# Loading the mask rows later in each step of the second layer's attention

## The chip, the cores and the metric

The kernel runs on one core of a Trainium2 chip. Its time is the device time of one launch in microseconds (us). The profile is one execution of the whole program, read instruction by instruction; positions in it are us from the start of its span. The engines are PE (matmuls; PEld is its weight load), DVE, ACT, POOL and SP, which here only starts DMAs and waits for semaphores.

## The reference

Two layers, each a cross attention and a mixture-of-experts feed-forward. The change touches only the second layer's attention, which in short is this, for each of 8 batches and 16 heads of width 64:

```python
q = layernorm(latents) @ Wq          # 512 queries
k, v = kv_input @ Wk, kv_input @ Wv  # 1024 keys: 512 of the context, 512 of the latents
s = q @ k.T * SCALE                  # masked keys get a large negative bias
p = softmax(s)                       # max over the keys, exp, sum
out += (p @ v) @ Wo
```

The mask covers the 512 context keys of a batch (`mask_BxS2_bf1`); the other 512 keys are always valid.

## The kernel before

The attention of layer 1 is `layer1_pairs` (from line 1648). It works in 64 steps (`NSTEP`), one pair of heads of one batch each, after a prologue step with number -1. Step g finishes the attention of pair g and at the same time prepares pair g+1. What each engine does in a step, and in which order, stands in the table `WHOLE` (line 1533), one row for even steps and one for odd ones. All engines walk through the same row and take from it what is theirs:

- Q, KK, VV: projections of pair g+1 (PE, lines 1829, 1796 and 1836). ACT copies the results out as a high part (`QH`, `KH`) and counts semaphore `q_hi` or `k_hi`; DVE makes the low part (`QL`, `KL`).
- S0 to S7: scores of pair g+1 with queries on the partitions, only for their maxima (PE L1848). S0 to S3 cover the context keys; DVE adds the mask row held in `masked` and takes the maximum (L1976), two instructions per unit, one for each head. S4 to S7 need no mask (L1981). N combines the maxima (L1986).
- M, ST0 to ST7: the maxima are turned into a row block `QM`; then PE computes scores of pair g again, with keys on the partitions, in four terms (L1871). The first term multiplies `KM`, whose second row per head is the mask bias, by `QM`. ACT takes the exponential (L1936), POOL sums (L2032), PE multiplies by V (PV, L1805).
- den, r, O, YY: denominators, reciprocals, output projection.

Score units and projections take turns in three PSUM slots (`SLOTS = 3`, `slot_of`). `slot_free` on PE waits until the unit that held the slot before has been read. In an even step ST3 takes the slot of S0, S3 that of S1, S4 that of S2.

`KM` and `masked` exist twice; index j is the parity of the pair. For each step SP starts three DMAs that count the semaphore `mask_in[j]`: two rows of 4 KB into `KM[j]` and one transfer of 256 KB that writes one row of 512 biases to all 128 partitions of `masked[j]`. Two instructions wait for them: DVE before S0 of the same step (L1968), and PE before ST0 of the next step. SP's one queue of DMAs also carries the weights `W` (1.5 MB, in even steps, L1750 and L1755) and, in the middle of a batch (offset 2 of its second half), the keys' input `kv` of the next batch (2 MB, L1752).

Of the kernel before, what the change touches and what calls it, by code (L numbers as in the profile page):

```python
# [6 lines left out]
P = 128  # L7
B, S, D = 8, 512, 256
# [16 lines left out]
H1, HD1 = 16, 64  # L25
INNER = H1 * HD1
KEYS = 2 * S
NKT = KEYS // P
# [13 lines left out]
F32 = mybir.dt.float32  # L42
# [1511 lines left out]
def split(u):  # L1554

    kind = u.rstrip("0123456789")
    return kind, int(u[len(kind):] or 0)


def present(kind, st):  # L1560

    if not isinstance(st.g, int):
        return True
    if st.g == -1:
        return kind in ("Q", "KK", "VV", "S", "N")
    if kind in ("den", "r", "YY"):
        return st.g > 0
    if kind in ("Q", "KK", "VV", "S", "N"):
        return st.g < NSTEP - 1
    return st.g < NSTEP  # L1570
# [5 lines left out]
def order(st):  # L1576
    units = PROLOGUE if isinstance(st.g, int) and st.g == -1 else WHOLE[st.parity]
    return [split(u) for u in units if present(split(u)[0], st)]
# [34 lines left out]
def use(st, kind):  # L1613

    if isinstance(st.g, int) and st.g == -1:
        before = 0
    elif isinstance(st.g, int) and st.g == 0:
        before = 1
    elif isinstance(st.g, int) and st.g == NSTEP:
        before = 3 * NSTEP - 1  # L1620
    else:
        before = 3 * st.g
    return before + bank_uses(st).index(kind) + 1


def for_steps(eng, emit, unroll_halves=False):

    emit(Step(-1, 1, None))
    emit(Step(0, 0, 0, 0, 0, 0))

    def four(b, h):
        for off in range(1, 5):
            emit(Step(8 * b + 4 * h + off, off % 2, 4 * b + 2 * h + off // 2, b, h, off))

    with eng.Fori(0, B - 1) as b:
        if unroll_halves:
            four(b, 0)
            four(b, 1)
        else:
            with eng.Fori(0, 2) as h:  # L1640
                four(b, h)
    four(B - 1, 0)
    for off in range(1, 4):
        emit(Step(NSTEP - 4 + off, off % 2, NSTEP // 2 - 2 + off // 2, B - 1, 1, off))
    emit(Step(NSTEP, 0, NSTEP // 2, B - 1, 1, 4))


def layer1_pairs(nc, io, res, ident, kv_d, wsp, mb):

    with ExitStack() as ctx:  # L1650
# [6 lines left out]
        KH, KL, KM = ([sb(f"d_{n}{j}", [P, KEYS], F32R) for j in range(2)] for n in ("KH", "KL", "KM"))  # L1657
        QH, QL = ([sb(f"d_{n}{j}", [P, S], F32R) for j in range(2)] for n in ("QH", "QL"))
        QM = sb("d_QM", [P, S], F32R)
        masked = [sb(f"d_masked{j}", [P, S]) for j in range(2)]  # L1660
# [24 lines left out]
        mask_in = [sem(f"d_mask_in{k}") for k in range(2)]  # L1685
# [3 lines left out]
        MAXES = 3 * TPB + 1  # L1689
# [11 lines left out]
        def pair(st):  # L1701

            if isinstance(st.g, int) and st.g == -1:
                return 0, 0, 0
            return (st.parity + 1) % 2, st.g + 1, st.by2 + (1 if st.parity else 0)

        with nc.Block() as block:
            @block.sync
            def _(sp):
                sp.dma_start(kv[:, :, :, :].bitcast(F32), kv_d[0]).then_inc(kv_in, 16)  # L1710
                sp.dma_start(W[0][:, :, :, :, :].bitcast(F32), wsp[0]).then_inc(w_in[0], 16)

                sp.wait_ge(set_up, SET_UP)
                for j in range(2):
                    for h in range(2):
                        sp.dma_start(KM[j][h * HD1:h * HD1 + 1, :].bitcast(F32), onerow[:, :].bitcast(F32)
                                     ).then_inc(set_rows, 16)
                sp.wait_ge(set_rows, 4 * 16)
                sp.dma_start(W[1][:, :, :, :, :].bitcast(F32), wsp[1]).then_inc(w_in[1], 16)
                sp.dma_start(Wo[:, :, :], io["wo1"]).then_inc(wo_in, 16)  # L1720

                def emit(st):
                    j, gp, by2 = pair(st)
                    first = isinstance(st.g, int) and st.g == -1
                    if "KK" in (kind for kind, _ in order(st)):
                        if first or st.off == 0:
                            bb = 0
                        elif st.batch_half == 1 and st.off >= 3:
                            bb = st.b + 1
                        else:  # L1730
                            bb = st.b
                        if not first and not (isinstance(st.g, int) and st.g == 0):
                            sp.wait_ge(st_done, NKT * st.g)
                        for h in range(2):
                            sp.dma_start(KM[j][h * HD1 + 1:h * HD1 + 2, :].bitcast(F32),
                                         mb[bass.ds(bb, 1), :]).then_inc(mask_in[j], 16)
                        if not first and not (isinstance(st.g, int) and st.g == 0):
                            sp.wait_ge(max_done, MAXES * st.g)
                        sp.dma_start(masked[j][:, :], mb[bass.ds(bb, 1), 0:S].rearrange("o n -> (o n)"
                                     ).partition_broadcast(P)).then_inc(mask_in[j], 16)  # L1740
                    for what, _ in order(st):
                        if what == "KK" and not first and not st.parity:
                            sp.wait_ge(kk_done, gp + 1)
                            sp.wait_ge(bank_done, use(st, "Q"))
                            if st.off:

                                k = 1 if st.off == 2 else 0
                                nq = (2 * st.batch_half + (3 if st.off == 2 else 4)) % NQUAD
                                if not (isinstance(st.g, int) and st.g >= NSTEP - 4):
                                    sp.dma_start(W[k][:, :, :, :, :].bitcast(F32), wsp[nq]).then_inc(w_in[k], 16)  # L1750
                                if st.batch_half == 1 and st.off == 2 and not isinstance(st.b, int):
                                    sp.dma_start(kv[:, :, :, :].bitcast(F32), kv_d[bass.ds(st.b + 1, 1)].rearrange(  # L1752
                                        "b p a c n -> (b p) a c n")).then_inc(kv_in, 16)
                            else:
                                sp.dma_start(W[0][:, :, :, :, :].bitcast(F32), wsp[2]).then_inc(w_in[0], 16)  # L1755
                for_steps(sp, emit, unroll_halves=True)

            @block.tensor
# [368 lines left out]
```

## Time and profile before

| what | value |
|---|---|
| median of 3 runs | 3545.06 us (3544.59 to 3545.73) |
| time of the profiled execution | 3545.06 us |
| its span | 3543.5 us |
| PE busy | 3194.0 us, 90% |
| DVE busy | 2048.6 us, 58% |
| POOL busy | 1609.9 us, 45% |
| ACT busy | 1267.7 us, 36% |
| 16 DMA queues of SP, share | 12.5% |

Busy time is the sum of an engine's instructions; a share close to 100% in a stretch means that the engine has no room there. The steps of the attention that is changed run from about 1084 us to 2835 us (the first and the last start of L1871).

### The profile page before, as it was taken

What the parts mean: (1) busy time and instruction counts of PE and PEld (TensorE: products, weight loads), DVE (VectorE), ACT (ScalarE), POOL (GpSimd) and SP (SyncE); (2) the same over time, 40 slices, a digit from 0 to 9 for tenths busy, and PEclk for the clock granted to TensorE, in tenths of its full rate; (3) what the DMA queues carried; (4) which work ended last, traced back from release to release, by engine and by line L of the source; (5) the groups of instructions that cost most, each with busy time, mean ns of one, the idle gap of its engine ahead of it and who ended that gap; (6) DMA issues with size and microseconds to landing.
All of it is one profiled execution on the core that took longest, in us unless ns stands there. A gap on an engine that the chain in (4) does not pass through costs nothing. (4 is left out here: it accounts for less than half of the span.)

```text
span 3543.5 us, 56159 instructions
## 1 busy us (share of the span) xinstructions
PE 3194.0 (90%) x17981; PEld 2294.0 (65%) x17982; DVE 2048.6 (58%) x4478; ACT 1267.7 (36%) x1778; POOL 1609.9 (45%) x929
## 2 busy tenths in 40 slices
PE   5875999999439999999999999999999966699988
PEld 4655888888425666666666666666666655577766
DVE  5656555555555666666766667666676653122235
ACT  2332333333234444444444444444444432122222
POOL 4002333333304665666656666556665635500037
PEclk7995999999769999999999999999999958899999
DMA  4000000000471010110101101011010031321223
GB/s 109 1 1 9 14 13 9 13 12 6 151 266 47 31 69 30 65 45 30 68 28 67 45 30 68 27 68 45 30 68 28 7 106 59 133 77 62 63 70 109
DMA packets 89978, 192.94 MB, mean 54 GB/s; under 512 B 12768, under 2 KB 58152, under 8 KB 83760
## 3 DMA queue, kind: packets, MB, share of 16 engines
q1 hardware_dynamic: 73856, 152.84, 12.5%
q0 software_dynamic: 11392, 27.36, 2.5%
q10 hardware_dynamic: 4656, 11.80, 1.0%
q8 instruction: 40, 0.66, 0.1%
q14 instruction: 34, 0.28, 0.0%
HBM read 137.60 MB, written 54.30 MB: 54 GB/s over the span
## 5 line engine op out<-in xcount | busy, mean ns | idle before, releaser
L2032 POOL TENSOR_TENSOR d_acc<-d_acc,d_pr 128x1024 f32<-128x1024 f32 x384 | 938.4, 2444 | 90.9 <-ACT d_pr L1936 60.5
L1936 ACT ACTIVATE d_pr<-d_p 128x1024 f32<-128x1024 f32 x512 | 487.4, 1026 | 235.8 <-PE d_p L1871 235.4
L1805 PE MATMUL d_pO<-d_pr,d_V 128*64 128x512 f32 x2048 | 473.0, 599 | 0.0
L2032 POOL TENSOR_TENSOR d_acc<-d_pr 128x1024 f32<-128x1024 f32 x64 | 153.5, 2399 | 619.8 <-ACT d_pr L1936 619.8
L1981 DVE TENSOR_REDUCE d_nm<-d_p 128x2 f32<-128x1024 f32 x256 | 304.5, 1221 | 95.1 <-PE d_p L1848 95.1
L1976 DVE CUSTOM_DVE_ANT_0 d_biased<-d_p,d_masked 128x512 f32<-128x512 f32 x512 | 330.6, 688 | 32.0 <-issue 32.0
L909 POOL TENSOR_TENSOR e_hs<-e_hf,e_hs 128x512 fp32r<-128x512 f32 x136 | 175.7, 1292 | 365.2 <-ACT e_hs L886 365.2
L1805 PEld LDWEIGHTS d_pO<-d_pr,d_V 128*64 128x64 f32 x2048 | 135.4, 136 | 261.4 <-issue 235.0
L939 DVE SCALAR_TENSOR_TENSOR res<-e_pY,m_Wt,res 128x256 f32<-128x256 f32 x544 | 225.7, 477 | 45.7 <-PE e_pY L847 44.9
L1992 DVE RECIPROCAL d_rb<-d_rb 128x128 f32<-128x128 f32 x256 | 224.6, 919 | 8.6 <-ACT d_rb L1929 8.6
L847 PEld LDWEIGHTS e_pY<-e_Wd,e_hs 128*128 128x128 f32 x1632 | 213.5, 191 | 13.7 <-POOL e_hs L909 2.2
L847 PE MATMUL e_pY<-e_Wd,e_hs 128*128 128x256 f32 x1632 | 217.2, 283 | 2.6 <-POOL e_hs L909 2.6
L930 DVE TENSOR_TENSOR e_hf<-e_sl,e_pU 128x512 f32<-128x512 f32 x136 | 93.7, 689 | 216.1 <-ACT e_sl L883 216.1
L831 PE MATMUL e_pG<-m_XH,e_Wgu 128*128 128x512 f32 x816 | 212.2, 395 | 4.2 <-issue 4.2
L1848 PE MATMUL d_p<-d_KH,d_QH 64*128 64x512 f32 x1024 | 208.4, 443 | 5.2 <-DVE d_nm L1976 2.5
L1848 PEld LDWEIGHTS d_p<-d_KH,d_QH 64*128 64x128 f32 x1024 | 89.0, 184 | 190.2 <-issue 127.9
L1871 PE MATMUL d_p<-d_QM,d_KM 64*128 64x512 f32 x1024 | 208.7, 402 | 0.0
L831 PE MATMUL e_pU<-m_XH,e_Wgu 128*128 128x512 f32 x816 | 208.3, 391 | 0.0
L1921 ACT COPY d_V<-d_p 128x1024 f32<-128x1024 f32 x64 | 64.8, 1012 | 400.2 <-PE d_p L1836 400.2
L1871 PE MATMUL d_p<-d_QH,d_KL 64*128 64x512 f32 x1024 | 202.3, 390 | 0.0
L1871 PE MATMUL d_p<-d_QL,d_KH 64*128 64x512 f32 x1024 | 201.8, 389 | 0.0
L1871 PE MATMUL d_p<-d_QH,d_KH 64*128 64x512 f32 x1024 | 201.7, 388 | 0.0
(288 smaller groups left out, 5621.8 us busy)
## 6 DMA issues: line engine op xcount, KB each, us to landing
d_W<-w_split SPq DMA_DIRECT2D x32, 1536.0 KB, 6.4
kv_split<-c_ys SPq DMA_DIRECT2D x16, 1024.0 KB, 6.4
d_kv<-kv_split SPq DMA_DIRECT2D x8, 2048.0 KB, 10.6
d_masked<-mask_bias SPq DMA_DIRECT2D x64, 256.0 KB
x_slots<-m_zeros SPq DMA_DIRECT2D x1, 9088.0 KB, 29.8
b_x<-x_slots SPq DMA_DIRECT2D x71, 128.0 KB, 2.0
y_slots<-b_y SPq DMA_DIRECT2D x71, 128.0 KB, 1.7
w_split<-c_wq POOLq DMA_DIRECT2D x4, 1536.0 KB, 8.3
```

Source lines behind the costliest of these rows:

```text
L831: last = pe.matmul(out[u % 2][0:fw, :], lhsT, XH[:, xp, k, n * S:(n + 1) * S], start=start, stop=(k == DC - 1 and (wp, xp) == PASSES[-1]))
L847: last = pe.matmul(pY[n % 2][:, t, :], hs[0:fw, u % 2, hp, t * P:(t + 1) * P], Wd[j][0:fw, wp, f, :], start=(f == 0 and m == 0 and t % 2 = ...
L909: pool.tensor_tensor(hs[0:fw, u % 2, LO, :], hf[0:fw, u % 2, :], hs[0:fw, u % 2, HI, :].bitcast(F32), ALU.subtract).then_inc(lo_done, 1)
L939: dve.scalar_tensor_tensor(res[:, tile, :], pY[n % 2][:, t, :], Wt[:, tile, bass.ds(e + column, 1)], res[:, tile, :], ALU.mult, ALU.add).t ...
L1805: last = pe.matmul(pO[own[h], :], V[vb][:, s, par * P + h * HD1:par * P + (h + 1) * HD1], pr[:, s % PT, h, :], start=(s == 0), stop=(s == ...
L1848: last = pe.matmul(out[:, h, :], QH[j][own[h], qt * P:(qt + 1) * P], KH[j][own[h], m * S:(m + 1) * S], start=True, stop=True)
L1871: last = pe.matmul(out[:, h, :], k_[own[h], s * P:(s + 1) * P], q_[own[h], :], start=(i == 0), stop=(i == len(terms) - 1))
L1936: act.activation(pr[:, n % PT, :, :], slot(st, what, n)[:, :, :], ACT.Exp).then_inc(exp_done, 1)
L1976: dve.tensor_tensor_reduce(biased[:, h, :], out[:, h, :], masked[j][:, :], -1.0, MASKED, ALU.add, ALU.min, nm2[:, j, h * TPB + qt, m:m + 1 ...
L1981: dve.tensor_reduce(both, out[:, :, :], AX.X, ALU.max, negate=True).then_inc(max_done, 1)
L1992: dve.reciprocal(rb[:, quarter], rb[:, quarter]).then_inc(r_done, 1)
L2032: pool.tensor_tensor(acc[:, q, :, :], a, pr[:, s % PT, :, :], ALU.add).then_inc(acc_done, 1)
```

## The change

Before, SP starts the three mask DMAs at the head of a step, when the scores ST of the step before are done (`st_done`) and, for `masked`, the maxima of the step before (`max_done`). After, they stand in the walk through the step's units, at the unit Q, and wait for `q_hi` (ACT has copied this step's Q); the wait for `max_done` keeps its value, written differently. The transfers, their number and their destinations are the same, and so are the waits of PE and DVE.

```diff
-                    if "KK" in (kind for kind, _ in order(st)):
-                        if first or st.off == 0:
...
-                        if not first and not (isinstance(st.g, int) and st.g == 0):
-                            sp.wait_ge(st_done, NKT * st.g)
-                        for h in range(2):
-                            sp.dma_start(KM[j][h * HD1 + 1:h * HD1 + 2, :].bitcast(F32),
-                                         mb[bass.ds(bb, 1), :]).then_inc(mask_in[j], 16)
-                        if not first and not (isinstance(st.g, int) and st.g == 0):
-                            sp.wait_ge(max_done, MAXES * st.g)
-                        sp.dma_start(masked[j][:, :], mb[bass.ds(bb, 1), 0:S].rearrange("o n -> (o n)"
-                                     ).partition_broadcast(P)).then_inc(mask_in[j], 16)
                     for what, _ in order(st):
+                        if what == "Q":
...
+                            sp.wait_ge(q_hi, gp + 1)
+                            for h in range(2):
+                                sp.dma_start(KM[j][h * HD1 + 1:h * HD1 + 2, :].bitcast(F32),
+                                             mb[bass.ds(bb, 1), :]).then_inc(mask_in[j], 16)
+                            if not first and not (isinstance(st.g, int) and st.g == 0):
+                                sp.wait_ge(max_done, MAXES * gp - MAXES)
+                            sp.dma_start(masked[j][:, :], mb[bass.ds(bb, 1), 0:S].rearrange("o n -> (o n)"
+                                         ).partition_broadcast(P)).then_inc(mask_in[j], 16)
                         if what == "KK" and not first and not st.parity:
                             sp.wait_ge(kk_done, gp + 1)
                             sp.wait_ge(bank_done, use(st, "Q"))
```

The branch for KK, which starts the loads of `W` and `kv`, is unchanged. In the row of even steps KK stands ahead of Q ("M KK Q ST0 ..."), in that of odd steps behind it ("Q KK M ..."). SP's own order in the loop, before the change, for an odd step, the even step behind it, and the next odd one (`d_KM1`, `d_masked1` are written in even steps, `d_KM0`, `d_masked0` in odd ones; ISA and REGISTER_ALU rows belong to waits and addresses):

```order
L1735 DMA d_KM0<-mask_bias 1x1024 x2
L1738 REGISTER_ALU
L1739 DMA d_masked0<-mask_bias 128x512
L1733 ISA
L1735 DMA d_KM1<-mask_bias 1x1024 x2
L1738 REGISTER_ALU
L1739 DMA d_masked1<-mask_bias 128x512
L1743 REGISTER_ALU
L1744 ISA
L1750 DMA d_W1<-w_split 128x3072
L1733 ISA
L1735 DMA d_KM0<-mask_bias 1x1024 x2
```

In the changed kernel SP has this in the same place:

```order
L1736 DMA d_KM0<-mask_bias 1x1024 x2
L1739 ISA
L1740 DMA d_masked0<-mask_bias 128x512
L1743 REGISTER_ALU
L1744 ISA
L1750 DMA d_W1<-w_split 128x3072
L1736 DMA d_KM1<-mask_bias 1x1024 x2
L1739 ISA
L1740 DMA d_masked1<-mask_bias 128x512
L1734 REGISTER_ALU
L1736 DMA d_KM0<-mask_bias 1x1024 x2
```

In even steps the weight load has moved from behind the three mask DMAs to ahead of them. The order of PE, DVE, ACT and POOL is the same in both kernels.

## Rows read from the trace of the kernel before

**Rows 1.** Windows of the attention: us, busy of the engines, granted clock, DMA
```profile
1090.00:2840.00 1750.00, 1745.16 (x10708) 1114.36 (x10710) 1182.17 (x2316) 751.17 (x884) 1080.93 (x445) 1.00 0.12 44
```
**Rows 2.** Timeline of SP: start, us, engine, line, instruction
```profile
1042.84 0.42 SPq L1711 DMA_DIRECT2D d_W<-w_split  x1
1046.39 2.56 SPq L1716 DMA_DIRECT2D d_KM<-d_onerow  x4
...
1415.22 0.35 SPq L1750 DMA_DIRECT2D d_W<-w_split  x1
1429.23 0.60 SPq L1735 DMA_DIRECT2D d_KM<-mask_bias  x2
1430.01 0.36 SPq L1739 DMA_DIRECT2D d_masked<-mask_bias  x1
...
1470.68 0.35 SPq L1750 DMA_DIRECT2D d_W<-w_split  x1
1471.24 0.33 SPq L1752 DMA_DIRECT2D d_kv<-kv_split  x1
```
**Rows 3.** DMA issues by line: size of one, median us to landing
```profile
d_W<-w_split SPq DMA_DIRECT2D x32, 1536.0 KB, 6.4
...
d_kv<-kv_split SPq DMA_DIRECT2D x8, 2048.0 KB, 10.6
...
d_Wo<-in_wo_dram SPq DMA_DIRECT2D x1, 1024.0 KB, 8.5
```
**Rows 4.** Source lines 1716 (the four rows of 4 KB) and 1711 (W): landing
```profile
DMA to landing us min/median/max: 6.3/6.5/7.0
...
DMA to landing us min/median/max: 11.2/11.2/11.2
```
**Rows 5.** Timeline of PE in an even step
```profile
1421.07 0.40 PE L1871 MATMUL d_p<-d_QM,d_KM 64*128 64x512 f32 x2
...
1421.99 0.40 PE L1848 MATMUL d_p<-d_KH,d_QH 64*128 64x512 f32 x2
```
**Rows 6.** Timelines of ACT and DVE in the same even step
```profile
1415.23 0.60 ACT L1915 ACTIVATE d_QH<-d_pm 128x512 fp32r<-128x512 f32 x1 [0.27 <-PE d_pm L1796]
...
1418.55 0.06 DVE L1975 MEMSET d_turn<- 128x1 f32 x1 [1.74 <-PE d_p L1848]
...
1419.83 0.08 DVE L1976 DVE_READ_ACCUMULATOR2_ANT d_nm<- 128x1 f32 x1
```
**Rows 7.** Windows around DMA traffic, columns as in rows 1
```profile
1416.20:1421.30 5.10, 5.05 (x35) 2.62 (x32) 3.21 (x14) 2.86 (x3) 2.67 (x2) 1.00 0.83 308
...
1430.95:1432.95 2.00, 2.00 (x12) 0.45 (x8) 1.97 (x2) 0.00 (x0) 1.92 (x2) 1.00 0.55 131
1432.95:1434.00 1.05, 1.05 (x8) 0.66 (x7) 0.72 (x2) 0.59 (x1) 1.05 (x1) 1.00 0.00 0
1054.80:1063.30 8.50, 8.50 (x45) 7.41 (x44) 1.91 (x2) 1.75 (x3) 0.00 (x0) 0.82 0.87 334
1063.30:1064.80 1.50, 1.50 (x15) 1.50 (x14) 0.00 (x0) 0.88 (x1) 0.00 (x0) 1.00 0.79 228
```
**Rows 8.** Timeline of DVE in an odd step
```profile
1436.88 1.01 DVE L1986 TENSOR_TENSOR d_nm<-d_nm 128x8 fp32r<-128x8 f32 x1
...
1444.83 0.06 DVE L1975 MEMSET d_turn<- 128x1 f32 x1 [2.84 <-PE d_p L1848]
```
**Rows 9.** Windows in which the granted clock fell, columns as in rows 1
```profile
78.00:80.26 2.26, 0.00 (x1) 0.00 (x0) 2.19 (x5) 0.63 (x1) 2.26 (x2) 1.00 0.00 0
...
81.60:85.00 3.40, 3.40 (x9) 2.41 (x8) 2.92 (x5) 0.63 (x1) 0.83 (x1) 0.50 0.00 0
...
2821.70:2824.10 2.40, 0.08 (x1) 0.00 (x1) 2.28 (x3) 0.00 (x0) 2.25 (x1) 1.00 0.00 0
...
2825.90:2829.30 3.40, 3.40 (x16) 1.92 (x14) 1.67 (x2) 0.86 (x2) 0.00 (x0) 0.50 0.01 2
1076.40:1081.70 5.30, 5.30 (x15) 4.33 (x16) 0.00 (x0) 0.59 (x1) 0.00 (x0) 0.50 0.00 0
```

More of the change, by code:

```diff
@@ L1724, in emit @@
                     first = isinstance(st.g, int) and st.g == -1
-                    if "KK" in (kind for kind, _ in order(st)):
-                        if first or st.off == 0:
[L1727 to L1731, printed above, removed]
-                        if not first and not (isinstance(st.g, int) and st.g == 0):
-                            sp.wait_ge(st_done, NKT * st.g)
-                        for h in range(2):
-                            sp.dma_start(KM[j][h * HD1 + 1:h * HD1 + 2, :].bitcast(F32),
-                                         mb[bass.ds(bb, 1), :]).then_inc(mask_in[j], 16)
-                        if not first and not (isinstance(st.g, int) and st.g == 0):
-                            sp.wait_ge(max_done, MAXES * st.g)
-                        sp.dma_start(masked[j][:, :], mb[bass.ds(bb, 1), 0:S].rearrange("o n -> (o n)"
-                                     ).partition_broadcast(P)).then_inc(mask_in[j], 16)
-                    for what, _ in order(st):
+                    for what, _ in order(st):
+                        if what == "Q":
+                            if first or st.off == 0:
+                                bb = 0
+                            elif st.batch_half == 1 and st.off >= 3:
+                                bb = st.b + 1
+                            else:
+                                bb = st.b
+                            sp.wait_ge(q_hi, gp + 1)
[6 more added lines that the diff above has]
+                                         ).partition_broadcast(P)).then_inc(mask_in[j], 16)
                         if what == "KK" and not first and not st.parity:
```

## The prediction, made before the changed kernel ran

> **What bounds the kernel now.** I first read the page for its busy shares and then cut out the stretch that the change can reach. Between 1090 and 2840 us PE is busy 1745.16 of 1750.00 us at the full granted clock, against 1182 us for DVE, 1081 us for POOL and 751 us for ACT [rows 1]. So PE sets the pace of all steps, it has 5 us of idle time in all, and whatever makes PE wait there is added to the time nearly whole. Nothing on another engine can be won back: a gain is bounded by those 5 us.
>
> Next I read SP's timeline. In an even step it starts the load of W at 1415.22; the masks of the following steps start at 1429.23 and 1430.01, long before the step that needs them [rows 2]. So before the change the mask costs nothing. The question is when it lands after the change, and what PE has to wait for then. That needs three things: the place of the first use, the time of a mask transfer by itself, and its time behind another one.
>
> **First use.** In the even step ACT's copy of Q runs from 1415.23 to 1415.83, and DVE begins with S0, the first reader of the mask, at 1418.55, as soon as PE has delivered it [rows 6]. That is 2.7 us between the release of the new wait and the use. DVE has read S0 at 1419.91 (1419.83 + 0.08), 1.36 us after it began [rows 6]. PE takes that slot for ST3 at 1421.07 and the slot of S1 for S3 at 1421.99 [rows 5]. In an odd step DVE's N ends at 1437.89 (1436.88 + 1.01), which is what the masks' last wait asks for there, and S0 is begun at 1444.83: 6.9 us [rows 8].
>
> **A mask transfer by itself.** It was issued at 1430.01 [rows 2]; its bytes flow in the window 1430.95 to 1432.95 and none after that [rows 7]. The semaphore lags the bytes a little: W was issued at 1415.22 and lands after 6.4 us, at 1421.62 [rows 2, 3], and its bytes stop by 1421.30 [rows 7], a lag of 0.3. So the mask lands 1432.95 + 0.3 - 1430.01 = 3.2 us after its issue. From the first KM row to the issue of masked are another 0.78 us (1429.23 to 1430.01).
>
> **Behind another transfer.** All these DMAs go through SP's one queue. At 1042.84 W was issued behind kv, and from 1046.39 four rows of 4 KB each [rows 2]. These tiny transfers took 6.3 to 7.0 us to land [rows 4], twice what 256 KB take alone, so they stood behind the megabytes. A second place sizes it: W and Wo (2.5 MB, 2.62 million bytes) were issued at 1054.80 and 1055.17, and two full sets of mask DMAs behind them. The windows show 334 x 8.5 + 228 x 1.5 = 3.18 million bytes up to 1064.80 [rows 7]. Wo landed at 1055.17 + 8.5 = 1063.7 [rows 3], and with the lag of 0.3 the two sets at 1065.1, so one set adds 0.7 to 0.8 us to the landing of what is ahead of it. I take 0.8.
>
> The Trainium skill, DMA: Bandwidth & Descriptors, section "Queues, rings and completion order", says that the descriptors of one ring are begun in order but that a later transfer may finish ahead of an earlier one. This trace agrees on a small scale: the first tiny row was issued at 1046.39 and landed by 1053.4 (7.0 us), while W, issued ahead of it at 1042.84, landed at 1054.0 (11.2 us) [rows 2, 4]. By that the mask might land up to 0.6 us before W instead of 0.8 after it, and 30 steps would cost 1.4 us less each, 42 us in all.
>
> **The change part by part.** The number of DMAs, their sizes and all work on PE, DVE, ACT and POOL stay. The start moves from 14 us and more ahead of the use to 2.7 us ahead of it, and in even steps it moves behind the load of W, whose own start is unchanged (after KK and Q).
>
> (a) Odd steps, 32 and the prologue: masks issued from 1437.9, masked at the latest 0.8 later, landed by 1437.9 + 0.8 + 3.2 = 1441.9. S0 is begun at 1444.83, so 2.9 us are left: 0. In the prologue the masks stand behind W and Wo in either kernel, and land when these are done: 0. What PE needs of KM is wanted only in the next step: 0.
>
> (b) Even steps with a load of W but none of kv. Of the 32 loads of W two stand ahead of the steps (L1711, L1719), which leaves 30; of the 8 of kv one does (L1710), so 7 steps load both [rows 3] and 23 only W. The mask lands at 1421.62 + 0.8 = 1422.4 instead of being there at 1418.55. DVE has read S0 at 1422.4 + 1.36 = 1423.8, and PE resumes with ST3 at about 1423.9: it has been idle 2.8 us, since everything behind ST3 waits with it in its queue (S3, den, PV2 and on). ST3 then takes 0.92 (1421.99 - 1421.07) to 1424.8, but S1, which DVE reads in 1.28 more (1419.83 - 1418.55, as S0), frees its slot only at 1425.1. S3 starts at 1425.1 instead of 1421.99: 3.1 us late. Behind S3 PE has den and four PV matmul pairs before S4 asks for the next slot, in which DVE catches up, so nothing is added. Nor is anything won back, as PE has no idle time in the rest of the step [rows 1]. 23 x 3.1 = 71.3 us. Bounds: 1.7 us with the mask 0.6 ahead of W, 4.1 us with it 1.8 behind.
>
> (c) Even steps with W and kv: kv is issued at 1471.24, 0.56 after W at 1470.68 [rows 2], and lands 10.6 later [rows 3], at 1481.8; the mask at 1482.6. Measured from W's start that is 11.9 us instead of 7.2 (1422.4 - 1415.22) in (b), so S3 is 3.1 + 4.7 or 4.8 = 7.9 us late, and PE idle for 7.6 us. 7 x 7.9 = 55.3 us.
>
> (d) Two even steps near the end without a load: masked issued at 1415.83 + 0.8 = 1416.7, landed at 1419.9, 2.5 us earlier than in (b): 0.6 us each, 1.2 us.
>
> (e) The clock. In this trace PE's granted clock fell from 2.4 to 1.2 GHz after idle spells of 2.26 us (78.00 to 80.26) and of 2.4 us (2821.70 to 2824.10); the low stretches lasted 3.4 us each, 81.60 to 85.00 and 2825.90 to 2829.30, with PE busy throughout [rows 9]. In such a stretch PE does half its work: 1.7 us lost. With a new idle spell of 2.8 us in (b) I expect the same, but two cases don't tell that every spell does it; I take 8 in 10: 23 x 0.8 x 1.7 = 31.3 us. In (c) it surely falls during 7.6 us of idle time, and after a long spell of little work it came back only after 5.3 us of work (1076.40 to 1081.70) [rows 9], 2.65 us lost; between 1.7 and 2.65 I take 2.1: 7 x 2.1 = 14.7 us. Ends of this term: 12 us (only the long spells) and 23 x 2.65 + 7 x 2.65 = 79.5 us.
>
> Sum: 71.3 + 55.3 + 1.2 + 31.3 + 14.7 = 173.8 us. The profiled execution took 3545.06 us (span 3543.5), the same as the median, so the forecast is 3545.1 + 173.8 = **3719 us**.
>
> **The rivals.**
> - The wait is there, but the clock stays up in (b), since a spell of 2.8 us may fall where it does no harm: 3545.1 + 127.8 + 7 x 1.7 = 3685 us. For it: only two spells of such length bear on it. Against: both fell. With the mask also ahead of W (1.4 us less in 30 steps, 42 us) it is 3643 us.
> - The queue holds nothing up: the 256 KB share the engines with W and land 3.2 us after their issue. Then every even step is as in (d): 32 x 0.6 = 19 us, 3564 us. Against it stand the tiny rows with 6.3 us and more.
> - Not slower: the mask transfer is shorter by itself than I read from the window and passes W. The point from which it decides is a landing 0.6 us earlier than in (d), at 1419.3, that is 2.6 us after its issue at 1416.7: up to then the slots absorb it (DVE has read S0 before PE wants the slot at 1421.07). It costs 0 in all steps then: 3545 us. Against it: bytes still flowed 2.9 us after the issue. The Trainium skill, DMA: Bandwidth & Descriptors, section "Anatomy of one DMA", gives about 2.0 us and the bytes at 436 GB/s, an estimate of 2.6 us for 256 KB, which would just reach this point; the rows' 3.2 us go against it.
> - Dearer: landing 1 us later than I take and the clock low for 5.3 us each time: 23 x (4.1 + 2.65) + 7 x (8.9 + 2.65) + 1 = 237 us, 3782 us.
> - That the change doesn't do what it says can be put aside: SP's new order is in the section on the change.
>
> **How the numbers follow.** My forecast 0.63 (3719), clock up in (b) 0.21 (3643 to 3685), dearer 0.05, no hold-up in the queue 0.06, not slower 0.05. The range 3630 to 3765 holds the first two cases and their bounds. A difference under 0.2% (7 us) can't be told from no change here. Slower by more: 0.95; within: 0.04; faster: 0.01, since only 5 us of idle time could be won.
>
> **What would show it.** In the changed trace, DVE's first L1976 of an even step should begin about 7.3 us after SP's L1750, and 11.9 us where kv is loaded, with an idle spell before it; PE should show idle spells of 2.8 and 7.6 us ahead of L1871 in those 30 steps and no new ones in odd steps; and the granted clock of 1090 to 2840 should no longer be 1.00. PE idle before ST0 of a step, or a masked transfer landing within 3 us of W's start, would show the prediction wrong; an unchanged PE share would show it wrong at the root.

## The result, and the profile after

The changed kernel takes 3733.14 us (median of 4 runs, 3724.88 to 3734.24), the kernel before 3544.82 us: a ratio of 1.0525, 95% interval 1.0508 to 1.0544. It is slower by 188 us. The profiled execution took 3740.06 us (span 3738.4), 195 us more than the profiled one of before; where times of steps are compared below, it is against these 195 us.

The windows of the attention, each as in [rows 1] (length, busy us of PE, PEld, DVE, ACT, POOL, granted clock, DMA share, GB/s), and below them three windows in which the clock was low:

```profile
1090.00:3030.00 1940.00, 1816.71 (x10674) 1135.96 (x10676) 1182.50 (x2328) 748.35 (x882) 1071.85 (x442) 0.95 0.11 40
1149.10:1152.50 3.40, 3.40 (x12) 1.05 (x10) 2.87 (x14) 1.23 (x2) 1.46 (x1) 0.50 0.00 0
1640.60:1647.40 6.80, 6.01 (x20) 2.61 (x22) 4.57 (x23) 1.61 (x2) 2.59 (x2) 0.50 0.00 0
1268.60:1278.80 10.20, 4.86 (x16) 2.25 (x18) 5.20 (x24) 1.43 (x2) 1.48 (x1) 0.50 0.27 113
```

The stretch is 190 us longer than the one of [rows 1]. PE is busy for 1817 us instead of 1745, for the same matmuls (the counts differ by what falls at the windows' edges), and idle for 123 us instead of 5; the clock is 0.95 instead of 1.00. DVE, ACT and POOL do the same work as before. So the time went into idle PE and slow PE, and nowhere else. From one copy of Q (L1915) to the next, an odd step takes 33.6 us in both kernels, while an even one went from 21.85 us to 27.4 (mean of 22) with W alone and to 31.9 (mean of 7) with kv.

The timelines of SP, DVE and PE in one even step with W (start, length, engine, line, instruction, and in brackets the idle time before it and what ended it):

```profile
1139.64 0.35 SPq L1750 DMA_DIRECT2D d_W<-w_split  x1
1140.27 0.60 SPq L1736 DMA_DIRECT2D d_KM<-mask_bias  x2
1141.05 0.36 SPq L1740 DMA_DIRECT2D d_masked<-mask_bias  x1
...
1146.89 0.06 DVE L1975 MEMSET d_turn<- 128x1 f32 x1 [5.67 <-DMA d_masked<-mask_bias]
...
1145.14 0.50 PE L1848 MATMUL d_p<-d_KH,d_QH 64*128 64x512 f32 x2
1148.31 0.50 PE L1871 MATMUL d_p<-d_QM,d_KM 64*128 64x512 f32 x2 [2.67 <-DVE d_nm L1976]
```

DVE now begins S0 7.25 us after W's start (3.3 in [rows 2, 6]), and the trace names the mask's DMA as what it waited for. PE began ST3 5.85 us after W's start in [rows 2, 5]; now it is 8.67 us, after 2.67 us of idle time ahead of it, which DVE's reading of S0 ended. Where kv is loaded too:

```profile
1260.49 0.35 SPq L1750 DMA_DIRECT2D d_W<-w_split  x1
1261.06 0.34 SPq L1752 DMA_DIRECT2D d_kv<-kv_split  x1
1261.85 0.60 SPq L1736 DMA_DIRECT2D d_KM<-mask_bias  x2
1262.64 0.36 SPq L1740 DMA_DIRECT2D d_masked<-mask_bias  x1
...
1272.53 0.06 DVE L1975 MEMSET d_turn<- 128x1 f32 x1 [10.45 <-DMA d_masked<-mask_bias]
...
1273.94 0.79 PE L1871 MATMUL d_p<-d_QM,d_KM 64*128 64x512 f32 x2 [7.44 <-DVE d_nm L1976]
```

12.0 us from W's start to S0, 7.44 us of idle PE. The view of waits for the whole stretch has the sums of both waits (who waited for whom, us, times, longest):

```profile
DVE d_turn L1975 <- DMA d_masked<-mask_bias: 197.7, 28, 10.6
...
PE d_p L1871 <- DVE d_nm L1976: 118.3, 30, 7.6
```

30 waits of PE, one for each step with a load of W, and together nearly all of its 123 us of idle time.

### The profile page after: what moved, and what is told of

It is laid out like the page before. It is cut to its first block and busy times, and to the rows that moved or that the text cites. A ratio compares the mean times of both kernels' runs of the same rounds, so it can differ in the third digit from the quotient of the medians.

```text
span 3738.4 us, 56130 instructions
## 1 busy us (share of the span) xinstructions
PE 3267.2 (87%) x17981; PEld 2314.5 (62%) x17982; DVE 2046.4 (55%) x4478; ACT 1267.6 (34%) x1778; POOL 1606.4 (43%) x929
## 3 DMA queue, kind: packets, MB, share of 16 engines
q10 hardware_dynamic: 4656, 11.80, 0.9%
## 5 line engine op out<-in xcount | busy, mean ns | idle before, releaser
L1805 PE MATMUL d_pO<-d_pr,d_V 128*64 128x512 f32 x2048 | 493.3, 620 | 0.0
L1805 PEld LDWEIGHTS d_pO<-d_pr,d_V 128*64 128x64 f32 x2048 | 143.6, 144 | 293.9 <-issue 250.4
L1871 PE MATMUL d_p<-d_QM,d_KM 64*128 64x512 f32 x1024 | 217.9, 420 | 118.3 <-DVE d_nm L1976 118.3
L1975 DVE MEMSET d_turn<- 128x1 f32 x512 | 30.2, 59 | 404.0 <-PE d_p L1848 200.6
```

What stands on the lines that cost most here:

```text
L1805: last = pe.matmul(pO[own[h], :], V[vb][:, s, par * P + h * HD1:par * P + (h + 1) * HD1], pr[:, s % PT, h, :], start=(s == 0), stop=(s == ...
L1871: last = pe.matmul(out[:, h, :], k_[own[h], s * P:(s + 1) * P], q_[own[h], :], start=(i == 0), stop=(i == len(terms) - 1))
```

## The experiments

The theory to be tested: the mask lands late because it stands behind W and kv; PE then waits for the slot of S0; and the idle spell brings the clock down. The rivals were that the late start alone costs, that bandwidth and not order makes the mask late, and that what goes beyond PE's wait is something other than the clock.

### Undone in even steps (e2)

```diff
-                    for what, _ in order(st):
-                        if what == "Q":
+                    if "KK" in (kind for kind, _ in order(st)) and not st.parity:
+                        ...                       # masks at the head, waits as before the change
+                    for what, _ in order(st):
+                        if what == "Q" and st.parity:
```

> The change undone in even steps only: there the masks start at the head of the step as in the kernel before; in odd steps they still wait for Q's copy. My theory prices odd steps at 0 (mask landed 2.9 us ahead of S0): 3545 us, within 5 us of the kernel before. Rival (the late start costs in odd steps too, hidden in my sum by the clock term, up to 1 us in each of 32): 3560 to 3577 us.

Measured: 3545.59 us, ratio 1.0002 (0.9992 to 1.0012).

```profile
1090.00:2840.00 1750.00, 1744.92 (x10700) 1113.59 (x10698) 1183.62 (x2321) 751.09 (x884) 1079.66 (x444) 1.00 0.12 44
```

PE is as busy as in [rows 1]. The late start costs nothing in the 32 odd steps, to within some 4 us in all; all of the loss is in the even ones.

### W behind the masks (e1)

```diff
-                    for what, _ in order(st):
+                    for what, _ in sorted(order(st), key=lambda u: u[0] == "KK"):
```

> The changed kernel, but in even steps SP starts the load of W (and kv) behind the three mask DMAs of the same step, no longer ahead of them; the masks still wait for Q's copy. Queue theory (the mask lands late because it stands behind W and kv in SP's queue): the mask lands 3.2 us after its issue, S3 of an even step comes 0.6 us late, 32 x 0.6 = 19 us, no clock loss: 3564 us. Rival (the late start behind Q's copy is what costs, whatever is ahead of it): near the changed kernel, 3733 us. Rival (the mask shares the engines with W's bytes in whichever order): also above 3650 us.

Measured: 3624.95 us, ratio 1.022 (1.0203 to 1.0237). 108 us of the loss are gone, so what stands ahead of the mask is its main part. But 79 us are left where I expected 19: PE idles 1.7 us on average in the steps with W alone, and the clock fell in 3 of these 22 and in 4 of the 7 with kv. The SP and DVE timelines of a step, and the DMA windows of it:

```profile
1140.14 0.55 SPq L1736 DMA_DIRECT2D d_KM<-mask_bias  x2
1140.88 0.36 SPq L1740 DMA_DIRECT2D d_masked<-mask_bias  x1
1141.37 0.35 SPq L1750 DMA_DIRECT2D d_W<-w_split  x1
...
1145.68 0.06 DVE L1975 MEMSET d_turn<- 128x1 f32 x1 [4.57 <-PE d_p L1848]
...
1140.90:1142.70 1.80, 1.77 (x16) 1.13 (x12) 0.20 (x1) 1.80 (x3) 0.00 (x0) 1.00 0.24 76
1142.70:1145.20 2.50, 2.48 (x12) 0.85 (x12) 0.00 (x0) 0.89 (x1) 2.36 (x1) 1.00 0.96 274
```

S0 begins 4.8 us after the mask's issue, where 3.2 us and a little for DVE's start were expected, and the engines of the DMAs are full (0.96) from 1142.70 on, with W's bytes, which were issued 0.5 us behind the mask. Being ahead in the queue did not keep the mask's bytes together: by the trace's records of single transfers the last of its 128 pieces of 2 KB ends 4.2 us after the issue here, and 2.9 us after it in the odd step behind, where no W follows. The line names PE as what ended the wait. That it was the mask is read from these records and from the next kernel, which differs only in W's start and names the mask.

### W behind the landing of the masks (e6)

```diff
                             sp.wait_ge(bank_done, use(st, "Q"))
+                            sp.wait_ge(mask_in[j], 48 * by2 + 48)
```

on top of e1's edit.

> As e1 (W and kv behind the masks in even steps), but SP also waits until the masks have landed before it starts W. e1 cost 79 us where I expected 19; its masks landed 5.6 to 6.5 us after Q's copy began, against 4.2 to 4.9 in steps with no other transfer, so W's bytes slowed them though they were issued behind. If that is all, the masks land at 4.2 to 4.9 now in every even step, S3 is 0.2 to 0.9 us late, the clock stays up, and W, landing some 11 us after Q's copy, is still early for the next step: 3545 + 32 x 0.6 = 3564 us (3552 to 3577). Rival (e1's 79 us come from elsewhere, the wait for Q's copy itself): 3600 us and more. Rival (W now late for the next odd step): PE idle ahead of L1796 and over 3600 us.

Measured: 3565.82 us, ratio 1.0064 (1.0047 to 1.0081).

```profile
1137.52 0.36 SPq L1740 DMA_DIRECT2D d_masked<-mask_bias  x1
1140.83 0.35 SPq L1751 DMA_DIRECT2D d_W<-w_split  x1
...
1141.03 0.06 DVE L1976 MEMSET d_turn<- 128x1 f32 x1 [3.29 <-DMA d_masked<-mask_bias]
...
1090.00:2860.00 1770.00, 1759.11 (x10688) 1111.65 (x10686) 1179.83 (x2312) 750.65 (x884) 1076.64 (x443) 1.00 0.12 44
```

The mask has landed when SP starts W at 1140.83, 3.3 us after its issue; S0 begins 3.5 us after it, and the clock is 1.00 again. The even steps are 0.7 us longer than before the change (0.86 with kv). So a late start alone costs 21 us, and W's and kv's traffic, ahead of the mask or right behind it, the rest. W itself, landing some 11 us after Q's copy, was not late for anyone.

### The masks through another queue (e3)

```diff
                             act.mul(QH[j][:, :], pm[:, :], SCALE1).then_inc(q_hi, 1)
+                            act.wait_ge(q_hi, gp + 1)
+                            for h in range(2):
+                                act.dma_start(KM[j][...], mb[...]).then_inc(mask_in[j], 16)
+                            act.wait_ge(max_done, MAXES * gp - MAXES)
+                            act.dma_start(masked[j][:, :], ...).then_inc(mask_in[j], 16)
```

and nothing of it on SP.

> The changed kernel with the mask DMAs started by ACT, just behind its copy of Q, so that they go through ACT's queue; W and kv stay on SP's. ACT's program has its halves of a batch written out for this, as SP's has. Queue theory: the mask no longer stands behind W, lands some 3.2 to 4 us after its issue, and even steps lose 0.5 to 1.5 us each (the mask, and ACT's own issue time ahead of the exponentials): 3560 to 3595 us. Rival (it is the engines' bandwidth, not the order in one queue): the mask lands with W all the same, 3700 us and more.

Measured: 3717.4 us, ratio 1.0484 (1.0467 to 1.0502). The rival was right. The page has the masks' bytes on the other queue (q10 moved 11.80 MB before), and the timelines and DMA windows of a step show them no earlier:

```profile
q1 hardware_dynamic: 64384, 135.54, 10.4%
q0 software_dynamic: 11392, 27.36, 2.4%
q10 hardware_dynamic: 14128, 29.10, 2.3%
...
1142.80 0.32 SPq L1734 DMA_DIRECT2D d_W<-w_split  x1
...
1144.16 0.37 ACTq L1914 DMA_DIRECT2D d_masked<-mask_bias  x1
...
1149.91 0.06 DVE L1975 MEMSET d_turn<- 128x1 f32 x1 [5.52 <-DMA d_masked<-mask_bias]
...
1143.70:1147.60 3.90, 3.38 (x24) 1.88 (x22) 0.70 (x2) 2.83 (x3) 0.73 (x1) 1.00 0.95 347
1147.60:1149.40 1.80, 1.80 (x10) 0.47 (x6) 0.00 (x0) 0.02 (x1) 1.72 (x2) 1.00 0.69 273
```

S0 begins 7.1 us after W's start, against 7.25 in the changed kernel, and 5.75 us after the mask's own issue. Over the 22 steps with W alone it is 7.5 us on average in both kernels. With kv it was 12.8 us. The records of single transfers show why: the mask's 128 pieces began 3.5 us after their issue (1147.69), when 113 of W's 128 had begun. What holds the mask up is therefore not SP's queue as such: bytes that were issued earlier on another queue hold it up just as well. "Behind another transfer" was right as an order in time; "in one queue" was not needed for it. The clock was low in 13 of the 22 steps with W alone, for 3.4 us each, and not in 21 as in the changed kernel; the 16 us that this run is faster go with that, and why it fell less often is not shown.

The Trainium skill, DMA: Bandwidth & Descriptors, section "Queues, rings and completion order", says that a DMA engine takes turns between the queues that have work for it, and drains a whole packet of some 9 to 17 descriptors before it turns to the next. That a mask on its own queue passes W does not follow from this, and in this run it did not. How W is cut into such packets no run here shows.

### Half the bytes ahead of the mask (e5)

```diff
-  sp.dma_start(W[k][:, :, :, :, :].bitcast(F32), wsp[nq]).then_inc(w_in[k], 16)
+  sp.dma_start(W[k][:, HI, :, :, :].bitcast(F32), wsp[nq][:, HI]).then_inc(w_in[k], 16)
```

and the same for the load of line 1755.

> The changed kernel, but each of the 30 loads of W inside the steps brings only the high parts (768 KB instead of 1.5 MB; the low parts of the first two loads stay in use, so the outputs differ). My theory: the mask's landing follows W's, which comes about 2.1 us earlier (768 KB at the 370 GB/s of the trace); S3 is 1.0 us late instead of 3.1 in 23 steps, PE idles 0.7 us and the clock stays up; the 7 steps with kv lose 5.8 us and some 2.5 for the clock: 3545 + 23 + 41 + 18 + 1 = 3628 us. Rival (the cost is a fixed one of late masks, not one of the bytes ahead): 3733 us.

The kernel leaves out the low parts of these loads, so its outputs differ. Measured: 3636.72 us, ratio 1.0267 (1.0249 to 1.0284), against 3628 expected.

```profile
1090.00:2920.00 1830.00, 1765.38 (x10634) 1114.87 (x10634) 1176.92 (x2321) 743.45 (x876) 1070.93 (x440) 0.99 0.09 30
```

In the 22 steps with W alone in the loop S0 begins 5.5 us on average after the start of Q's copy instead of 7.5, PE idles 0.9 us instead of 2.9, none of them has a low clock, and they cost 1.5 us instead of 5.5. The price follows the bytes, and it falls by more than the bytes when the idle spell is short.

### PE kept busy while it waits (e4)

```diff
+  if s == 3 and not st.parity and present("Q", st):
+      pe.wait_ge(bank_read, use(st, "Q"))
+      for _ in range(12):
+          pe.matmul(pm[:, :], KH[q][:, 0:P], QH[q][:, :], start=True, stop=True)
```

> The changed kernel with 12 extra matmuls (128x512 into the bank pm, which is free there; their result is written over later) in every even step right ahead of ST3, where PE idles. They take about 2.6 us, which the idle spell of 2.6 to 3.3 us covers in the steps with W alone. My theory: what goes beyond the waits is the clock. With PE kept busy the clock stays up in these 23 steps and only the wait remains, 23 x 3.1; in the 7 steps with kv 4.9 us stay idle, 7 x (7.9 + 2.2); steps without a load lose 2 us each: 3545 + 71 + 71 + 5 = 3692 us. Rival (the rest is not the clock but later waits): 3733 us or more, as the extra matmuls change nothing else.

Measured: 3701.93 us, ratio 1.044 (1.0422 to 1.0457). PE does more and the kernel is 31 us faster than the changed one. The extra matmuls and ST3 behind them:

```profile
1147.48 0.49 PE L1848 MATMUL d_p<-d_KH,d_QH 64*128 64x512 f32 x2
1147.90 3.06 PE L1866 MATMUL d_pm<-d_QH,d_KH 128*128 128x512 f32 x12
1150.89 0.50 PE L1875 MATMUL d_p<-d_QM,d_KM 64*128 64x512 f32 x2
...
1090.00:2980.00 1890.00, 1852.01 (x11008) 1178.05 (x11004) 1177.60 (x2323) 742.59 (x874) 1072.72 (x441) 0.99 0.11 41
```

They take 3.0 us, about as long as the spell (2.9 us on average). The 22 steps with W alone in the loop cost 3.5 us each instead of 5.5, and none has a low clock; the 7 with kv still have one. The 2.0 us between the two are the clock's share of such a step, taken away by itself, and the 3.5 us are what the wait costs alone.

### The same delay without any change of the DMAs (e7, e8)

On the kernel before, with the masks early. Four reciprocals, then two and five:

```diff
                             if n == 0:
                                 dve.wait_ge(mask_in[j], 48 * by2 + 48)
+                                if not st.parity:
+                                    for k in range(4):
+                                        ...               # not in the very first step
+                                            dve.wait_ge(spent, 4 * st.by2 + k)
+                                        dve.reciprocal(waste[:, :], one[:, :]).then_inc(spent, 1)
```

> The kernel before, its masks early as ever, with four reciprocals (128x128, 0.92 us each, into an unused tile) put on DVE right before S0 in the 32 even steps: the same delay of S0's read, some 3.7 us, without any change of the DMAs. My theory: what costs is PE's wait for that slot and the clock behind it, whatever delays DVE: S3 3.0 us late and PE idle 2.7 us in 32 steps, and a clock loss like that of the changed kernel, where 187.7 us at the low clock in 30 steps cost 94 us, of it some 2.7 per step with W alone: 3545 + 32 x (3.0 + 2.7) = 3727 us, 3700 to 3740. Rival (the DMA traffic beside the wait matters, or DVE's later work pays): under 3660 or over 3760 us.

> As e7 with two reciprocals in place of four: S0's read comes 1.9 us late in the 32 even steps. In e7 (3.7 us, PE idle 2.5 us) the 29 steps measured cost 2.8 us for the wait and 1.7 us for the clock each on average, with low stretches of 0, 3.4 or 6.8 us. My theory: the wait part falls by the 1.84 us taken off, to 0.9 us a step, PE idles 0.7 us or less, and a spell that short leaves the clock up: 3545 + 32 x 0.9 = 3574 us, and no low stretch in the steps. Rival (the clock follows every new spell, however short): 3545 + 32 x 2.6 = 3628 us.

> As e7 with five reciprocals: S0's read comes 4.6 us late, PE idles 3.4 us in each of the 32 even steps, as in the longest spells of the changed kernel (3.35 us). My theory: the wait part is 3.7 us a step, and the clock part grows with the spell's length, as between e7 (2.5 us idle, 3.4 us low on average in the steps with W alone) and the changed kernel (2.9 us idle, 4.96 us low): 6 us low or more, 3 us lost: 3545 + 32 x (3.7 + 3.0) = 3759 us (3740 to 3780). Rival (the clock costs the same 1.7 us as in e7): 3718 us.

| reciprocals | measured, us | expected | PE idle per step | low clock per step | cost per step |
|---|---|---|---|---|---|
| 2 | 3580.12 | 3574 | 0.52 | 0 | 1.1 |
| 4 | 3687.59 | 3727 | 2.50 | 3.41 | 4.4 |
| 5 | 3733.59 | 3759 | 3.49 | 4.50 | 5.9 |

(Idle, low clock and cost are means over the 22 even steps with W alone in the loop, in us; the cost is against 21.85 us.) The line of PE that resumes, with four reciprocals:

```profile
1148.50 0.50 PE L1872 MATMUL d_p<-d_QM,d_KM 64*128 64x512 f32 x2 [2.50 <-DVE d_nm L1983]
```

The mechanism is confirmed: a late read of S0 costs most of this with the DMAs untouched, with two reciprocals the clock stays up and the price is the wait alone, with four it jumps. The runs with four and five both missed the ranges that I had set, 3700 to 3740 and 3740 to 3780 us. The clock's part was too high each time, as I had taken it from the changed kernel. Half of the low time, an upper bound since PE was idle in some of it, is 1.7 us a step with four reciprocals, where I had set 2.7, and 2.25 with five, where I had set 3.0. Between the two costs a spell of 2.9 us would come to about 5.0 us, an estimate; the changed kernel paid 5.5, with 4.96 us of low clock. So the clock's part is not a smooth function of the spell's length, and 0.5 us a step is not accounted for by the delay alone.

## Why the prediction came out as it did

The forecast was 3719 us, the range 3630 to 3765; measured are 3733. Step by step:

- **PE has no room, so its waits are added whole.** Right: odd steps kept their 33.6 us, even ones lost all that PE idled, and more.
- **The mask lands 0.8 us behind W.** DVE began S0 7.5 us after W's start on average (7.1 to 7.9); expected 7.3. With kv 12.1; expected 11.9. The landing was right to 0.3 us. The reason given, one queue, was too narrow (e3).
- **(a) Odd steps 0.** Right (e2).
- **(b) 23 steps, 3.1 us of wait.** 22 of them cost 5.51 us each. PE's spell in them was 2.59 to 3.35 us, 2.9 on average, expected 2.8. The clock was low for 4.96 us, and PE was busy in 4.6 of these, which is 2.3 us lost; 3.2 are left for the wait. Alone it costs more: the one of the 22 steps whose clock stayed up took 3.5 us more than before, for 2.88 us of idle PE (its window is shown below), and so did e4's. The 23rd, the first even step of all (W from L1755), cost 2.5 us with 2.0 us of idle PE and the clock up.
- **(c) 7 steps with kv, 7.9 + 2.1 us.** Measured 10.05 us each. Its parts were off and cancelled: PE did 4.8 us of work at the low clock, 2.4 us lost, which leaves 7.6 for the wait.
- **(d) Two steps without a load, 0.6 us.** Of the one that can be read from copy to copy: 22.30 us against 21.73.
- **(e) The clock in (b): the term that was mis-sized.** I took 8 in 10 spells, each with 3.4 us of low clock, 1.36 us a step and 31 us in all. Measured: 21 of 22 spells in the loop brought it down, ten of them for 3.4 us and eleven for 6.8. The 2.3 us a step are 50 us in all, 19 more than forecast (by e4's 2.0 us it is 44, and the wait takes up the rest). Wait and clock of (b) together came to 22 x 5.51 + 2.5 = 123.7 us against 102.6, and these 21 us are the whole difference between 173.8 and 195 us. That the median of 3733 us is only 14 above the forecast is closer than the working was, as the profiled run, which the terms are read from, took 7 us more.

The window of the step whose clock stayed up, the line of PE that belongs to the second window at low clock above, and a window of the kernel before:

```profile
1325.96:1351.29 25.33, 22.34 (x132) 12.38 (x133) 17.62 (x37) 9.43 (x12) 16.16 (x7) 1.00 0.20 73
1641.39 0.79 PE L1871 MATMUL d_p<-d_QM,d_KM 64*128 64x512 f32 x2 [2.65 <-DVE d_nm L1976]
1071.50:1076.40 4.90, 1.59 (x5) 0.61 (x5) 4.72 (x7) 0.00 (x0) 0.00 (x0) 0.50 0.00 0
```

The first two windows at low clock tell the two lengths apart. At 1148.31 PE resumed while the clock was still up; it fell at 1149.1 and was low for 3.4 us. In the second the clock fell at 1640.6, before PE resumed at 1641.4, and it stayed low until 1647.4, for 6.8 us. The same holds in all 21 steps of this kernel: the ten short stretches began after PE had resumed, the eleven long ones 0.5 to 1.0 us before. It is no rule for every kernel: in e7 seven stretches began 0.3 to 0.4 us before PE resumed and lasted only 3.4 us. The pair 1076.40 to 1081.70 of [rows 9], 5.3 us at low clock after work had begun, was of the second kind, as the clock was low ahead of it too (0.50 from 1071.50 on), and I had used it only for (c) and for the ends of the range.

The rival "no hold-up in the queue" (3564 us) fell with the 7.25 us from W's start to S0, but its price was right: e6, where nothing holds the mask up, took 3565.8 us. "Not slower" fell with it: by itself the mask needs 3.3 us and the steps lose 0.7 us. The 2.6 us that the prediction sets beside it rest on figures that the Trainium skill, DMA: Bandwidth & Descriptors, section "Anatomy of one DMA", gives for transfers started by GpSimd; this one is started by SP, and the 3.3 us decide. "The clock stays up" (3643 to 3685 us) fell with the windows at 0.50. "Dearer" (3782 us) fell with the landing, 7.5 us to S0 and not 8.3, though its 5.3 us of low clock each time came near the 4.96 measured.

## What to carry to other kernels

A small transfer that is needed soon is priced by what was issued just ahead of it, on either of the two queues tried, and just behind it, not by its size alone. In this kernel from its issue to its use 256 KB took 3.5 us alone, 4.8 with 1.5 MB right behind it, and 5.8 with these ahead. If such a transfer can't start early, hold the big one back until it has landed. When a wait on the bound engine is priced, look at the granted clock too: a spell of 2.5 to 3 us on PE cost 4.4 to 5.5 us here, one of 0.5 us cost 1.1 and one of 0.9 us 1.5, with the clock up.

## What the runs showed of the hardware that was not expected

- A second hardware queue gave the mask no way past 1.5 MB already issued on the first: S0 began 7.5 us after W's start on average, with it and without, and the mask's bytes began when 113 of W's 128 pieces had begun.
- 1.5 MB issued 0.5 us behind 256 KB on the same queue delayed their use by 1.3 us, from 3.5 to 4.8 us.
- In the changed kernel's steps with W alone a low stretch of the clock that began 0.5 to 1.0 us before PE resumed lasted 6.8 us in each of eleven steps, one that began after it 3.4 us in each of ten. With four reciprocals on DVE, seven that began 0.3 to 0.4 us before PE resumed lasted 3.4 us.
- Extra matmuls in an idle spell of PE made the kernel faster, 3702 us against 3733, by keeping the clock up.
